# Attention matrices through the output banks, an earlier key product, and 22 of 102 weight pieces moved out of the attention stage

## What was changed

The matrices aT leave through the two output banks, so bank pm no longer carries them, and the turns of the next tile's context no longer wait for aT. VectorE makes aT in step 5 ahead of the maxima of the queries instead of behind them. In steps 1 to 4 the first of the two key products is issued ahead of the turns of ek. ScalarE copies g_sb ahead of ekT in step 3. GpSimd splits 5 of the 6 pieces of each of the first 16 experts in the first stage, none behind the 16th tile; the other 22 pieces are split through new buffers in the norm stage (12) and in the logits stage (10).

```diff
+        EARLY = PIECES - 1
+        LATER = [(r, PIECES - 1) for r in range(E)] + [(E, c) for c in range(PIECES)]
+        LATER_FIRST = 12
...
                     def prep(t, parity):
 
                         pe.wait_ge(ctx_loaded[parity], 16 * (t // 2 + 1) if isinstance(t, int) else 8 * (t - parity) + 16)
-                        at_least(pe, aT_ready, 2 * t - 2)
                         at_least(pe, kv_copied, t)
...
+                            between = s in (1, 2, 3, 4)
+                            if real(t, s, 0) and between:
+                                pe.wait_ge(sctx_ready, j + 1)
+                                at_least(pe, ek_ready, g)
+                                nc.tensor.matmul(pk[:, :], wkh[:, c * P:(c + 1) * P], sctx[:, parity, b, :],
+                                                 start=True, stop=False)
                             if real(t, s, 1):
                                 at_least(pe, ek_ready, g)
                                 at_least(pe, pT_ready, g - 3)
...
                                 last.then_inc(ek_turned, 1)
                             if real(t, s, 0):
-                                pe.wait_ge(sctx_ready, j + 1)
-                                at_least(pe, ek_ready, g)
-                                nc.tensor.matmul(pk[:, :], wkh[:, c * P:(c + 1) * P], sctx[:, parity, b, :],
-                                                 start=True, stop=False)
+                                if not between:
+                                    pe.wait_ge(sctx_ready, j + 1)
+                                    at_least(pe, ek_ready, g)
+                                    nc.tensor.matmul(pk[:, :], wkh[:, c * P:(c + 1) * P], sctx[:, parity, b, :],
+                                                     start=True, stop=False)
                                 nc.tensor.matmul(pk[:, :], wkl[:, c * P:(c + 1) * P], sctx[:, parity, b, :],
                                                  start=False, stop=True).then_inc(kp_done, 1)
...
-                                        last = nc.tensor.matmul((pm, po[parity])[b][d:d + C, h // 2 * C:(h // 2 + 1) * C],
+                                        last = nc.tensor.matmul(po[(1 + parity + b) % 2][d:d + C, h // 2 * C:(h // 2 + 1) * C],
                                                                 g_sb[r, h * D:(h + 1) * D], mt[r, h, :], start=True, stop=True)
                                 last.then_inc(aT_done, 1)
...
+                            if s == 3 and real(t, 0, 8):
+                                at_least(act, g_done, 4 * t)
+                                at_least(act, aT_done, t - 1)
+                                nc.scalar.activation(g_sb[:, :], pg[:, :], ACT.Copy).then_inc(gsb_done, 1)
                             if real(t, s, 1):
                                 at_least(act, ek_turned, g)
                                 at_least(act, g_done, 4 * t + (s - 5) // 2 + 1)
                                 nc.scalar.activation(ekT[:, (s - 1) % 4, :, :], tr[:, :].rearrange(
                                     "p (i c) -> p i c", c=P), ACT.Copy).then_inc(ekT_ready, 1)
-                            if s == 3 and real(t, 0, 8):
-                                at_least(act, g_done, 4 * t)
-                                at_least(act, aT_done, t - 1)
-                                nc.scalar.activation(g_sb[:, :], pg[:, :], ACT.Copy).then_inc(gsb_done, 1)
...
-                            if s < PIECES and (not isinstance(t, int) or t <= E):
-                                split_piece(t, s)
...
+                            if s < EARLY and (not isinstance(t, int) or t < T):
+                                split_piece(t, parity, s)
...
+                            if s == 5 and real(t, 0, 8):
+                                attention(t, parity)
+                            if real(t, s, 0):
                                 dve.wait_ge(qp_done, g + 1)
                                 logits = pq[s % 2][:, :].rearrange("p (h d) -> p h d", d=D)
                                 maxima = own.mark(nc.vector.tensor_reduce(mx[:, s % 2, :], logits, AX, ALU.max))
...
+        def store_later(sp, first, last, buffers):
...
+            load(first)
+            load(first + 1)
+            for q in range(first, last):
+                r, c = LATER[q]
+                row, cols = slice(r * P, r * P + P), slice(c * N, (c + 1) * N)
+                sp.wait_ge(piece_split, EARLY * T + q + 1)
+                for part, kept in ((buffers[1], w_hi), (buffers[2], w_lo)):
+                    sp.dma_start(kept[row, cols], part[:, q % 2, :].bitcast(f32)).then_inc(piece_stored[q % 2], 16)
+                if q + 2 < last:
+                    load(q + 2)
+            for i in range(2):
+                sp.wait_ge(piece_stored[i], 16 * (EARLY * T + last))
+
+        def split_later(pool, first, last, buffers):
+
+            source, high, low = buffers
+            for q in range(first, last):
+                k = EARLY * T + q
+                pool.wait_ge(piece_loaded[q % 2], 16 * (k // 2 + 1))
+                pool.wait_ge(piece_stored[q % 2], 32 * (k // 2))
+                nc.gpsimd.tensor_copy(high[:, q % 2, :], source[:, q % 2, :]).then_inc(piece_high, 1)
+                pool.wait_ge(piece_high, k + 1)
+                nc.gpsimd.tensor_tensor(low[:, q % 2, :], source[:, q % 2, :], high[:, q % 2, :].bitcast(f32),
+                                        ALU.subtract).then_inc(piece_split, 1)
...
+                store_later(sp, 0, LATER_FIRST, later_a)
...
+                split_later(pool, 0, LATER_FIRST, later_a)
...
+                    store_later(sp, LATER_FIRST, len(LATER), later_b)
...
+                    split_later(pool, LATER_FIRST, len(LATER), later_b)
```

More of the change, by code:

```diff
@@ L304, in refill, with load_piece @@
                         sp.dma_start(ct[:, parity, :], ctx_kv[bass.ds(row, P), :]).then_inc(ctx_loaded[parity], 16)
-                    def load_piece(row, c):
+                    def load_piece(row, c, place):
                         source = wgu[row, c * N:(c + 1) * N] if c * N < GU else wd[row, c * N - GU:(c + 1) * N - GU]
-                        sp.dma_start(piece[:, c % 2, :], source).then_inc(piece_loaded[c % 2], 16)
+                        sp.dma_start(piece[:, place, :], source).then_inc(piece_loaded[place], 16)
                     def pieces(t, parity):
@@ L315, in pieces @@
                         after = slice(t * P + P, t * P + 2 * P) if fixed else bass.ds(sp.snap(t * P + P), P)
-                        for c in range(PIECES):
-                            cols = slice(c * N, (c + 1) * N)
-                            sp.wait_ge(piece_split, PIECES * t + c + 1 if fixed else sp.snap(PIECES * t + c + 1))
+                        for c in range(EARLY):
+                            cols, place = slice(c * N, (c + 1) * N), (EARLY * parity + c) % 2
+                            sp.wait_ge(piece_split, EARLY * t + c + 1 if fixed else sp.snap(EARLY * t + c + 1))
                             if not fixed:
                                 sp.sem_inc(passed)
[L321 to L326, removed]
+                            sp.dma_start(w_hi[row, cols], piece_hi[:, place, :].bitcast(f32)).then_inc(piece_stored[place], 16)
+                            sp.dma_start(w_lo[row, cols], piece_lo[:, place, :].bitcast(f32)).then_inc(piece_stored[place], 16)
+                            if c + 2 < EARLY:
+                                load_piece(row, c + 2, place)
+                            elif not fixed or t < T - 1:
+                                load_piece(after, c + 2 - EARLY, place)
                             if c == 3 and (not fixed or t < T - 2):
                                 refill(t, parity)
-                    load_piece(slice(0, P), 0)
-                    load_piece(slice(0, P), 1)
+                    load_piece(slice(0, P), 0, 0)
+                    load_piece(slice(0, P), 1, 1)
                     with sp.Fori(0, (T - 2) // 2) as u:
@@ L334, in _ @@
                         pieces(2 * u + 1, 1)
-                    for t in range(T - 2, E + 1):
+                    for t in range(T - 2, T):
                         pieces(t, t % 2)
                     for i in range(2):
-                        sp.wait_ge(piece_stored[i], 32 * (PIECES // 2) * (E + 1))
+                        sp.wait_ge(piece_stored[i], 32 * (EARLY * T // 2))
                 NW = 6 * 16
@@ L592, in tile, with split_piece @@
                                                         ALU.mult).then_inc(p_ready, 1)
-                            if s < PIECES and (not isinstance(t, int) or t <= E):
-                                split_piece(t, s)
-                    def split_piece(t, c):
-                        at_least(pool, piece_loaded[c % 2], 16 * (PIECES // 2 * t + c // 2 + 1))
-                        at_least(pool, piece_stored[c % 2], 32 * (PIECES // 2 * t + c // 2))
```

(40 more changed lines are left out.)

## The computation

```python
x = x + tanh(g_xattn[0]) * L0_xattn(layernorm(x), ctx, ctx)
x = x + tanh(g_ffn[0])   * L0_ffn(layernorm(x))             # 24 logits a row, Sinkhorn, mixing
x = x + tanh(g_xattn[1]) * L1_xattn(layernorm(x), ctx, ctx)
x = x + tanh(g_ffn[1])   * L1_ffn(layernorm(x))             # 17 experts, weights Wg, Wu, Wd

def L0_xattn(q, k, v):                    # 8 heads of 64, 512 columns
    qh, kh, vh = Wq q, Wk k, Wv v
    qh = softmax(qh, axis=d) * scale;  kh = softmax(kh, axis=n)
    context = einsum('bhdn,bhen->bhde', kh, vh)
    out = Wo einsum('bhde,bhdn->bhen', context, qh) + bo
    return out / norm(out) * g * sqrt(DIM)
```

## Where the time went without the edit

| | |
|---|---|
| median of 3 runs | 1610.68 us (1608.93 to 1611.81) |
| profiled execution: time, span | 1610.95 us, 1609.1 us |
| TensorE matmul busy | 1214.0 us (75%) |
| VectorE busy | 1053.1 us (65%) |
| GpSimd busy | 773.0 us (48%) |
| ScalarE busy | 682.0 us (42%) |
| mean granted TensorE clock | 0.864 |

### One profiled run, no edit

How to read it: one execution, slowest core, us unless ns; L and a number is a source line. 1 busy time by engine, 2 the same in 40 slices (tenths; PEclk the granted TensorE clock), 3 DMA queues, 4 the chain that set the end, 5 groups by cost and what they waited for, 6 DMA issues and landing times. The chain is left out here.

```text
span 1609.1 us, 29834 instructions
## 1 busy us (share of the span) xinstructions
PE 1214.0 (75%) x8231; PEld 936.9 (58%) x8231; DVE 1053.1 (65%) x2594; ACT 682.0 (42%) x1452; POOL 773.0 (48%) x832
## 2 busy tenths in 40 slices
PE   4699888998889856400019865778799999998997
PEld 3466666666666656400019832435688778776785
DVE  7877777777777555599987798789333333332338
ACT  4677777777777622300015322110233333332331
POOL 4798999989998810000016322000254545554440
PEclk9999999999999976555559966558899999999999
DMA  7444445435454420410000000401668688999977
GB/s 243 128 151 136 152 154 161 152 124 160 148 166 141 142 82 0 179 43 0 0 0 0 0 0 0 164 22 51 252 113 235 134 255 217 268 268 284 263 164 266
DMA packets 92022, 218.02 MB, mean 135 GB/s; under 512 B 15200, under 2 KB 15456, under 8 KB 87328
## 3 DMA queue, kind: packets, MB, share of 16 engines
q1 hardware_dynamic: 73440, 172.17, 31.1%
q0 software_dynamic: 18496, 44.78, 13.9%
HBM read 125.29 MB, written 91.62 MB: 135 GB/s over the span
## 5 line engine op out<-in xcount | busy, mean ns | idle before, releaser
L1531 POOL DMA_INDIRECT xg<-normed,token_of x79 | 77.6, 983 | 255.2 <-DVEq L1966 125.2
L1984 DVE TENSOR_TENSOR xt_lo<-bank,xt_hi 128x512 fp32r<-128x512 f32 x89 | 61.5, 691 | 175.4 <-ACT xt_hi L1782 175.4
L1648 PE MATMUL bank<-ring_hi,xt_hi 128*128 (+1 forms) x356 | 150.4, 422 | 15.5 <-SPq L1467 13.8
L1538 POOL DMA_INDIRECT routed<-out_sb,comb x79 | 125.4, 1588 | 75.3 <-DMA routed<-out_sb,comb 54.7
L1088 PE MATMUL bank<-pre,y 128*128 128x128 f32 x128 | 17.9, 285 | 177.6 <-DVE y L1147 177.6
L662 DVE TENSOR_REDUCE nmax<-bank 128x1 f32<-128x512 f32 x128 | 88.1, 688 | 93.9 <-PE bank L416 93.6
L1648 PE MATMUL bank<-ring_hi,xt_lo 128*128 (+1 forms) x356 | 143.0, 402 | 0.0
L1648 PE MATMUL bank<-ring_lo,xt_hi 128*128 (+1 forms) x356 | 141.9, 398 | 0.0
L603 POOL TENSOR_TENSOR piece_lo<-piece,piece_hi 128x512 fp32r<-128x512 f32 x102 | 131.3, 1287 | 8.2
L589 POOL TENSOR_TENSOR pq_sb<-eq,rq 128x512 f32<-128x512 f32 x128 | 133.5, 1043 | 0.0
L1764 ACT ACTIVATE silu<-bank 128x256 f32<-128x256 f32 x95 | 36.5, 384 | 210.8 <-PE bank L1648 210.6
(11 more groups left out here) (338 smaller groups left out, 3551.3 us busy)
## 6 DMA issues: line engine op xcount, KB each, us to landing
ring_hi<-w_hi SPq DMA_DIRECT2D x18, 1536.0 KB, 8.3
ring_lo<-w_lo SPq DMA_DIRECT2D x18, 1536.0 KB, 13.2
w_hi<-piece_hi SPq DMA_DIRECT2D x102, 256.0 KB, 2.1
w_lo<-piece_lo SPq DMA_DIRECT2D x102, 256.0 KB, 2.4
piece<-in_wgu SPq DMA_DIRECT2D x68, 256.0 KB, 3.6
piece<-in_wd SPq DMA_DIRECT2D x34, 256.0 KB, 2.9
routed<-zeros SPq DMA_DIRECT2D x34, 256.0 KB, 3.0
comb<-routed SPq DMA_DIRECT2D x32, 256.0 KB, 5.2
```

Of the source, the lines that this page charges most:

```text
L1531: G.indirect_dma_start(xg[:, j % 4, :], None, normed, bass.IndirectOffsetOnAxis(index, 0)).then_inc(xg_loaded[j % 4], 16)
L1538: G.indirect_dma_start(routed[a % 2], bass.IndirectOffsetOnAxis(row_to[:, a:a + 1], 0), out_sb[:, a % 3, :], None, compute_op=ALU.add).the ...
L1648: last = nc.tensor.matmul(gu_bank[n % 2][:, :].rearrange("p (r m i) -> p r m i", r=1, m=2), v[:, c, :], w[:, :, :, c, :], start=(c == 0 an ...
```

## Forecast, written ahead of the run

TensorE was taken to set the pace where the change acts, with GpSimd the next limit. 22 us from the periods plus 4.5 at the stage's end minus 2 gave 24.5 us off: 1586 us, between 1570 and 1602.

## On the chip

New time over old: 0.9921, so faster.

| | before | after |
|---|---|---|
| median of 8 runs each | 1608.51 us (1605.89 to 1613.23) | 1595.24 us (1591.63 to 1603.03) |
| ratio | | 0.9921, 95% interval 0.9898 to 0.9944 |
| profiled execution: time, span | 1610.95, 1609.1 us | 1595.21, 1593.4 us |
| mean granted TensorE clock | 0.864 | 0.86 |

The account below looks back on a forecast made before the run.

Parts of the forecast that it names:

- TensorE sets the pace, GpSimd stays below it: First stage: TensorE's matmuls busy 29.57 of 33.5 us, GpSimd 30.06; GpSimd loses about 2 us a period, staying below it.
- 22 us from the periods: First stage: 1.9 us a period counted from TensorE's waits, taken as 1.5 over 15 periods.
- The attention matrices: TensorE's wait for aT in the first stage, 1.3 us a period: 1.1 of it would go.
- The earlier g_sb: TensorE's wait for g_sb in the first stage, 0.8 us a period: copying it earlier gives 0.5.
- a later ekT: First stage: the price named for the earlier g_sb, with no size of its own.
- The leading key product: First stage: fills part of TensorE's wait for pT in four steps of eight, 0.3 us a period.
- The discount of a fifth: First stage: some of the 1.9 us a period turns up as other waits, so 1.5 was taken.
- nothing later in the period makes up for a stopped TensorE: First stage: so the waits for aT, pT and g_sb (1.3, 0.9, 0.8 us a period) are all on the path.
- 4 to 5 us from the end of the stage: End of the first stage: it waits 6.00 us for the last weight pieces; moving those gives 4 to 5.
- 2 us lost in the norm stage: Norm stage: 12 pieces need about 41 us, just filling its 42.5; VectorE may slow a little beside GpSimd, charged 2.
- 0 in the logits stage: Logits stage: its 10 pieces fit beside TensorE at the half clock and cost nothing.
- The way to the other side: Norm and logits stages lose 10 us each, first-stage waits only change names: about 1620 us; chance of slower 0.07.

## Review

### Why the prediction was right or wrong

**The outcome.** The change made the kernel 0.8% faster, from 1608.51 to 1595.24 us (ratio 0.9921, 0.9898 to 0.9944), because the output product, which waits for the attention matrices, comes about 1 us earlier in each period of the first stage, of which 0.69 is kept: TensorE turns the next tile's context while VectorE still makes the matrices, and VectorE makes them ahead of the maxima of the queries. These two together, alone on the kernel before, took it to 1598.73 us (ratio 0.9932) and the period of the first stage (the time of one tile) from 33.31 to 32.62 us; the whole change has 32.52. The 22 moved weight pieces are worth nothing: with them alone the kernel took 1612.75 us (ratio 1.0018, 0.9997 to 1.0039), and with everything but them 1596.54 (0.9919). The prediction named 1586 us, 24.5 us less than before, as a sum of four terms (22 from the periods, 4.5 at the end of the stage, 2 lost in the norm stage, 0 in the logits stage). Direction and range (1570 to 1602) held; the gain is about half of what was forecast.

**TensorE sets the pace, GpSimd stays below it: right in the main, but not in every step.** GpSimd was busy for 30.06 of 33.5 us and looked like the next limit. With all pieces left in the first stage and the new orders the period was 32.52 us, the same as with one piece in six gone, so the moved pieces have no part in it. The pieces that stay do: between VectorE's key maxima of steps 4 and 5, of the eight steps of a tile, VectorE waits for GpSimd's sums, 0.97 us in some periods of the kernel after (that interval is then 4.41 us) and 0.27 in the others (3.71).

**22 us from the periods: mis-sized, and here most of the error lies.** The last tile's keys and values come 10.95 us earlier, and the drain, from there to the end of the stage, is 2.64 us shorter: 13.6 us in place of 22. Of the 2.64 us a part is due to the pieces: with them alone moved the drain was 1.57 us shorter. Taken apart:

- The attention matrices, 1.1 us a period predicted, 0.69 measured. The wait itself behaved as said: the interval from step 5 to 6 fell from 5.71 to 4.69 us. But the next one grew from 4.20 to about 4.56. VectorE's subtraction for the queries (qs) now stands behind the matrices, ScalarE waits 1.18 us for it and only then comes to the context's copy and exponential, and so its copy of the turned keys ends just before the turns of the query products, which TensorE starts 0.40 us late. The prediction took time from a wait without asking which engine would be late next. How the gain splits between the banks and VectorE's order no run shows; in the kernel before the turns of the context took 0.59 us (313.28 to 313.87) and the maxima that aT now overtakes 0.68, so by estimate each is worth about half.
- The earlier g_sb, 0.5 us predicted, about 0 measured. With it and the new path of the matrices, but the key product put back, the period was 32.64 us; with the new path alone 32.62. The wait for g_sb (11.2 us in 440) disappeared, and the wait for the matrices behind it grew from 6.2 to 14.1. The interval from step 3 to 4 fell from 4.00 to 3.28 us, and the next rose from 3.68 to 4.40, as VectorE now waited some 0.95 us for GpSimd's sums there; the two together stayed at 7.68. The price of "a later ekT" that the prediction named is not what took the gain.
- The leading key product, 0.3 us predicted, 0.12 measured (32.64 without it, 32.52 with it). It fills the wait for the freed bank, 12.6 us, but it also leaves less work between the turns of the keys and those of the query products, which share that bank: the waits there rose from 16.8 to 22.5 us. What it gives shows between the key maxima of steps 3 and 5: about 7.45 us in most periods of the kernel after and 7.68 in the others, and 7.68 in all periods from the third to the fourteenth tile with the key product put back. Which of the two a period takes goes with whether GpSimd's cast of a weight piece takes 0.61 or some 1.1 us, as it meets an instruction of VectorE within 0.1 us. So the 0.12 us are not the filled wait itself but how often that meeting goes GpSimd's way.

The discount of a fifth for waits that turn up again was the right thought and far too small: of the 1.9 us counted, 0.79 came off the period. The step behind it, that nothing later in the period makes up for a stopped TensorE, did not hold: of the named waits, 3.0 us a period in the kernel before, other waits took back about three quarters.

**4 to 5 us from the end of the stage: about right.** The wait there fell from 6.17 to 0.48 us, 5.69 off, and as much (6.17 to 0.49) with the pieces alone moved.

**2 us lost in the norm stage: mis-sized.** It lost 6.23 us (42.54 to 48.77) in the kernel after, and 8 to 9 in other kernels with the same code there. The reason named was the right one, VectorE beside GpSimd, and the pieces did fit in the stage: the last GpSimd split ended at 601.2, 41.7 us into the stage (about 41 were forecast) and ahead of VectorE's end at 608.2. In the kernel after VectorE was busy for 44.09 us in that stage against 38.10. With the same transfers and GpSimd nearly idle it was 38.16, and the stage took 42.72 us. The timeline of the kernel after shows how:

```profile
572.25 0.73 DVE L901 SCALAR_TENSOR_TENSOR x_all<-scaled,gain,x_all 128x512 f32<-128x512 f32 x1
572.28 1.83 POOL L839 TENSOR_TENSOR later_a<-later_a 128x512 fp32r<-128x512 f32 x1
...
573.56 0.57 DVE L806 TENSOR_SCALAR mv<-moments 128x2 f32<-128x2 f32 x1
```

The copy of two columns, 0.16 us without GpSimd, starts at 573.56 and ends at 574.13, just behind GpSimd's operation (until 574.11); and that operation, which overlaps VectorE's update, took 1.83 us, where the same splits in the quiet end of the first stage before took 1.26. The Trainium skill, "SBUF — State Buffer", section "SBUF: two separate sides", says that VectorE and GpSimd share one pair of ports which goes to one of them for a whole instruction, and on VectorE's side concerns those with two SBUF inputs or in a two-port mode. The trace agrees: the update (two SBUF inputs) grows from 734 to 856 ns in the mean, while the product with one input from a bank (664 and 658) and the statistics with one input (685 and 682) stay. The small tensor_scalar grows from 161 to 387 ns; that it runs in a two-port mode no row shows.

**0 in the logits stage: right.** 42.36 us before and after, with ten pieces beside it. TensorE sets its length (busy for 39.76 us of it in both kernels, at a granted clock of 0.50), and VectorE's normalization there, though up to 1.5 us instead of 0.55, had the slack.

The 2.65 us that the rest of the program shows between the two profiles cannot be put down to the change: that part ranged over 5.7 us in eight kernels with the same code in it.

**The way to the other side.** The prediction gave about 1620 us if both stages lost 10 us and the periods gained nothing. From its own terms (1610.7 + 20 - 4.5) that comes to 1626. Neither loss came: the norm stage lost 6.23 us and the logits stage none.

### What to carry to other kernels

A wait that is taken off the limiting engine gives its time only as far as the next supplier can follow; list for each removed wait which producer the engine meets next and how late that one is, and here 0.79 us came off the period for 3.0 us of named waits that went. An order that brings one result forward puts another back: look for who waits for that one. A run with an engine's load left as it was tells whether the moved part of the load held the period, and only that: GpSimd, over 85% busy, still held VectorE up in one step of eight. Work put into the gap of an idle GpSimd is not free where VectorE bounds the stage (it cost 6.23 us here): count the VectorE instructions with two SBUF inputs and the small tensor_scalar ones that will meet it.

### What the runs showed of the hardware that was not expected

In this loop TensorE's clock fell behind some short waits in the middle of dense work. In the kernel after with the old path of the attention matrices TensorE stood idle for 1.75 to 2.10 us once a period; behind 8 of 12 such waits the granted clock of the next 2.5 us was between 0.50 and 0.72, its lower level for most or all of that time, and these periods took 34.5 to 35.0 us instead of 32.9 to 33.5. Behind 24 waits of 1.33 to 1.55 us in two other kernels it stayed at 1.00. What picked the 8 out of the 12 is open: waits of 1.75 us and of 2.10 are among both. Nor is it the length of the wait alone: in the thinner work at the end of the first stage the clock of the kernel before fell to 0.50 behind a wait of 0.92 us. That made a change whose waits grew by 0.2 to 0.6 us slower than the kernel before by 0.85% (1622.75 us), so a part of a change that is judged by taking it out can look worth more than it is: 27.5 us by this run (1622.75 against 1595.24), about 10 by adding it alone (1598.73 against 1608.51). The eight long periods account for about 12 us of the difference.

When VectorE and GpSimd meet, a few hundredths of a microsecond can decide which of them is held up. In the first stage a subtraction on VectorE (64x512) and a cast on GpSimd (128x512) start within 0.1 us of each other, once a period. In all 44 such meetings in four kernels one took its usual time and the other about 0.5 us more: 0.68 to 0.69 us on VectorE with 1.07 to 1.15 on GpSimd, or 1.14 to 1.17 on VectorE with 0.61 to 0.62 on GpSimd. Where VectorE started 0.02 us or more ahead GpSimd was held up, where it did not start ahead VectorE was, and at 0.01 us it went both ways. The period was about 0.23 us longer where GpSimd was held up.

How long the same 12 splits hold up the norm stage is not fixed either: 48.77, 50.50, 51.09 and 51.68 us in four kernels with the same code there. What sets it within that range was not tried.
